# Scale rows of the first gate and up blocks spread behind the key projection and kept in SBUF

## The chip, the cores and the metric

The kernel runs on all 8 cores of one Trainium2 chip, each core with one item of the batch and its own copy of the weights' stream. The time is the device time of the slowest core in microseconds. A core has TensorE (matmuls and transposes, writing to PSUM), VectorE, ScalarE, GpSimd (POOL) and SyncE, which here only issues DMAs.

## What is computed

A transformer layer for 128 positions and a model width of 512. First cross attention: `x + attention(layernorm(x), ctx)` with 32 query heads, 8 key and value heads of 128 columns, rotary positions and a softmax. Then a feed-forward with quantised weights:

```python
rs = jnp.repeat(scales, group_size, axis=0)          # one row of scales per 128 weight rows
rz = jnp.repeat(zeros, group_size, axis=0)
w  = (imatrix - rz) * rs                             # gate, up: 512 x 1792; down: 1792 x 512
gate = silu(x @ gate_proj); up = x @ up_proj
return (gate * up) @ down_proj                       # x = layernorm of the first sum; added to it at the end
```

## The kernel before

All work is laid out by hand, engine by engine, with semaphores. SyncE streams the weights in chunks of four blocks (128 rows each) through nine slots of the tile `raw`, in this order: k 0 and 1, v 0 and 1, then q 0 to 7 interleaved with o 0 to 7, then gate and up 0 to 3 (448 columns each), then down 0 to 3. A slot is loaded again once its old chunk is used up or split.

**Attention.** ctx is turned by TensorE and copied to cT; k and v are projected with fp32 products (`product_of_whole`, L937). x arrives later; VectorE normalises it (L833) while TensorE is at v. For each of 8 groups there follow the query projection, rope (VectorE), scores, exponentials (ScalarE), the division (POOL, L443), the turned probabilities, the weighing of the values and the output projection. Later weights are split: w_hi, a rounding by ScalarE (L470), and w_lo = raw - w_hi, by VectorE for a chunk's first piece (L669) and by POOL for its second (L431). The output projection takes three products per piece: w_hi with o_hi (L976), w_hi with o_lo (L963), w_lo with o_hi (L970). o_hi is ScalarE's (L515), o_lo VectorE's (L797, PSUM minus SBUF).

**Scales of gate and up.** A gate or up block holds integers; VectorE multiplies each in place by its scales (`multiply`, L677 to L692), each row of scales spread over all 128 partitions. Three sources serve this. For 12 blocks (gate 0, up 0, gate 1: SPREAD_ORDER) TensorE spreads the row: a product of a one-hot column of `pick` with `scale_hl` (the rows of scales, high and low part) into a PSUM bank, which VectorE reads (`spread`, L989 to L1003). There are four banks; three spreads stand behind an output projection (L1140), four at L1147, five inside gate 0 and up 0 (L949). For the other five chunks (up 1 to up 3, COPIED_CHUNKS) a DMA first writes every fourth partition (`seed_scale_copy`), and when that has landed three DMAs within SBUF fill the rest (`spread_scale_copy`, L337). Two of these copies have a tile of their own (`scale_early`), three lie where attention's tiles were (`scale_middle`), so SyncE waits for the front of attention with them (`wait_front`, L366). The scales of down come in the same two hops (L372, L343), the second issued by ScalarE.

**VectorE's order late in attention** (L839 to L868): the low part of o 6 (piece 0), block 0 of gate 0 multiplied, the low part of o 7, block 1 multiplied, o_lo of the last group, block 2 multiplied, the low part of the zero points (L779). Then the first sum, x_in (L872), and the centred xn in two halves.

**The second normalisation, called the hole here.** Behind the last output product TensorE has four spreads, four transposes of the identity as fillers (`warm`, L1148), the turning of xn, two more fillers (L1151), and then gate 0 as soon as ScalarE has copied the first half of xT (L616). The feed-forward works on the centred row; the reciprocal deviation comes in at silu (L599) and at the hidden product (L901). ScalarE issues the second hop of the scales between its activations (L611, L635, L636, L639, L641).

Of the kernel before, what the change touches and what calls it, by code (L numbers as in the profile page):

```python
# [7 lines left out]
F32 = mybir.dt.float32  # L8
# [44 lines left out]
WARM = (12, 3, 4, 2)  # L53


SCALE_ROWS = 32
SCALE_LO = 64
# [18 lines left out]
SCALE_CYCLE, ZERO_CYCLE = 6, 7  # L76
# [54 lines left out]
COPIED_CHUNKS = [CHUNK[kind, j] for j in range(1, FC) for kind in ("gate", "up")][1:]  # L131
EARLY_COPIES, MIDDLE_COPIES = 2, 3
# [4 lines left out]
SPREAD_ORDER = [n for n, (p, i) in enumerate(FFN_BLOCKS[:DOWN_BLOCKS]) if p.chunk not in COPIED_CHUNKS]  # L137
# [19 lines left out]
def build(nc, io):  # L157
    with ExitStack() as top:  # L158
# [17 lines left out]
        scale_early = sb(top, "scale_early", [P, EARLY_COPIES, KT, FW])  # L176
# [19 lines left out]
        with ExitStack() as a:  # L196
            ctx_in = sb(a, "ctx_in", [P, DM])
            scales = sb(a, "scales", [SCALE_ROWS, FW])
# [19 lines left out]
        with ExitStack() as f:  # L218

            scale_middle = sb(f, "scale_middle", [P, MIDDLE_COPIES, KT, FW])  # L220
            scale_d = sb(f, "scale_d", [P, FT, DM])
# [46 lines left out]
        def scale_copy(n):  # L268

            return scale_early[:, n] if n < EARLY_COPIES else scale_middle[:, n - EARLY_COPIES]  # L270
# [22 lines left out]
        s_pick, s_scale, s_squares = sem("s_pick"), sem("s_scale"), sem("s_squares")  # L293
        s_scale_d = [sem(f"s_scale_d{n}") for n in range(len(DOWN_PARTS))]
# [41 lines left out]

        def spread_scale_copy(e, n):  # L337

            e.wait_ge(s_copied[n], 16)
            for r in range(1, SEED):  # L340
                e.dma_start(scale_copy(n)[r:P:SEED], scale_copy(n)[0:P:SEED]).then_inc(s_copied[n], 16)
# [11 lines left out]
        def _(sp):  # L353
            def load_rows():

                sp.dma_start(zero_rows[:, :, :], io["zero_rows"]).then_inc(s_rows, 16)
                sp.dma_start(scales[:, :], io["scales"]).then_inc(s_scales, 16)

            def seed_scale_copy(n):

                rows = io["scale_rows"][n].rearrange("(k n) -> k n", k=KT)
                sp.dma_start(scale_copy(n)[0:P:SEED], rows.unsqueeze(0).broadcast_to([P // SEED, KT, FW])
                             ).then_inc(s_copied[n], 16)

# [15 lines left out]
            sp.dma_start(ctx_in[:, :], io["ctx"]).then_inc(s_ctx, 16)  # L380
            for c in CHUNKS:
# [25 lines left out]
                if c is CHUNK["o", LAST]:  # L407
                    seed_scale_copy(0)
                    seed_scale_copy(1)
                if c is CHUNK["gate", 1]:  # L410
                    spread_scale_copy(sp, 0)
                    spread_scale_copy(sp, 1)
                if c is CHUNK["up", 1]:
                    wait_front()
                    for n in (2, 3, 4):
                        seed_scale_copy(n)
# [46 lines left out]
        def _(act):  # L463
# [84 lines left out]
            def scale_hi():  # L548

                act.wait_ge(s_scales, 16)  # L550
                nc.scalar.copy(scale_hl[0:SCALE_ROWS, :], scales[:, :]).then_inc(s_scale_hi, 1)

            act.preload_act_table_set("natural_log_exp_and_others")

            act.wait_ge(s_ctxT, 1)
            nc.scalar.copy(cT[:, :, :], ps[:, BANK_X, :].rearrange("p (t q) -> p t q", t=KT)).then_inc(s_c_sb, 1)
            seed_rstd(0)
# [6 lines left out]
            for t in CYCLES:  # L564
# [22 lines left out]
                if t + 1 == SCALE_CYCLE:  # L587
                    scale_hi()
# [22 lines left out]
            spread_scale_copy(act, 2)  # L611

            wait_projected(act, GROUPS - 1)
            for n in range(len(HALVES)):
# [18 lines left out]
            for n in range(2, COLUMN_BLOCKS):  # L633
                own_stack(n)
            spread_scale_copy(act, 3)  # L635
            spread_scale_copy(act, 4)  # L636
            silu(1)
            keep_hT(0)
            spread_down_scales(act, 0)  # L639
# [14 lines left out]
        def _(dve):  # L654
# [22 lines left out]
            def multiply(b):  # L677
# [4 lines left out]
                if b in SPREAD_ORDER:  # L682
                    dve.wait_ge(s_scale, SPREAD_ORDER.index(b) + 1)
                    factor = scale_bank(b)
                elif b < DOWN_BLOCKS:
# [97 lines left out]
            def scales_lo():  # L783

                low = slice(SCALE_LO, SCALE_PARTS)
                dve.wait_ge(s_scale_hi, 1)
                nc.vector.tensor_tensor(scale_hl[low, :], scales[:, :], scale_hl[0:SCALE_ROWS, :].bitcast(F32), ALU.subtract
# [531 lines left out]
```

## Time and profile before

| what | us |
|---|---|
| median of three runs (lowest, highest) | 143.79 (142.92, 144.48) |
| the profiled execution | 143.91 |
| its span, core 4, the slowest | 141.8 |
| spans of the eight cores | 139.5 to 141.8 |

The profile is of one execution on the slowest core, core 4. PE is TensorE's matmuls, PEld its weight loads, DVE VectorE, ACT ScalarE, POOL GpSimd, SP SyncE; a q behind the name marks what the engine only issues. L950 is line 950 of the kernel. Of a group of instructions the rows give the start, the time from the first start to the last end, the names of what is written and read, the shape and how many there are; a bracket tells how long the engine had idled before it and what ended the wait. The times of matmuls reach a little past the next one's start, as they are pipelined.

### The profile page before, as it was taken

The page shows a single profiled execution, that of the slowest core. Times are in us where ns is not written, and L with a number is a line of the kernel's source. Part 1 is how long each engine was busy: PE and PEld are TensorE (multiplying, and loading weights), DVE is VectorE, ACT ScalarE, POOL GpSimd, SP SyncE. Part 2 cuts the span into 40 slices and gives each one's busy share as a digit, 9 for nine tenths or more (in the row PEclk, how much of TensorE's full clock was granted, in tenths as well). Part 3 has the DMA queues.
Part 4 walks back from the last instruction along what each step waited for, and adds up shares of the span by engine and source line. Part 5 has one row for each costly group of instructions (what it writes and reads, how often), then busy time and mean ns, then how long its engine had stood idle before and what let it go on. Part 6 is the DMA issues. An engine that isn't in the chain of part 4 may idle for free.

```text
span 141.8 us, 1749 instructions; the slowest of 8 cores (139.5 to 141.8 us)
## 1 busy us (share of the span) xinstructions
PE 135.9 (96%) x530; PEld 86.1 (61%) x530; DVE 101.4 (71%) x178; ACT 64.2 (45%) x148; POOL 34.4 (24%) x47
## 2 busy tenths in 40 slices
PE   5999999999999999999999999999999999979992
PEld 5834434566668677786778767585655554533481
DVE  3000249858896999996989948999688877189931
ACT  3100024343849997838199998807431103101100
POOL 1000000000143657574516677810000000000000
PEclk9999999999999999999999999999999999999999
DMA  4999999999999999999999999999999999950002
GB/s 106 195 305 313 323 318 314 341 332 329 333 322 337 305 321 318 257 309 407 313 302 296 314 418 397 305 298 400 324 272 356 426 332 423 426 242 19 0 0 74
DMA packets 13721, 41.57 MB, mean 293 GB/s; under 512 B 1616, under 2 KB 6256, under 8 KB 13456
## 3 DMA queue, kind: packets, MB, share of 16 engines
q1 hardware_dynamic: 12848, 36.52, 80.1%
q10 hardware_dynamic: 864, 4.95, 8.4%
q8 instruction: 4, 0.07, 0.2%
q14 instruction: 5, 0.04, 0.1%
HBM read 35.00 MB, written 0.26 MB: 249 GB/s over the span
## 4 chain that ended last, share of the span: by engine, by line
PE 53%; DMA 27%; SPq 6%; DVE 3%; POOLq 2%; issue 2%; POOL 2%; ACT 1%; ACTq 1%; DVEq 0%
PE ps L950 19%; DMA scale_d<-in_down_scales 12%; DMA raw<-in_wv 9%; PE ps L1014 6%; DMA scale_d<-scale_d 6%; PE ps L970 6%; PE ps L963 6%; SPq L402 6%; PE ps L976 6%; PE ps L1060 5%; PE ps L1078 4%; PE ps L1210 2%; POOLq L158 2%; DVE raw L692 2%; POOL w_lo L431 2%
## 5 line engine op out<-in xcount | busy, mean ns | idle before, releaser
L950 PE MATMUL ps<-raw,xT 128*128 128x448 f32 x64 | 26.2, 542 | 0.3 <-ACT sg L599 0.2
L470 ACT CAST w_hi<-raw 128x1024 fp32r<-128x1024 f32 x22 | 22.1, 1045 | 2.0 <-DMA raw<-in_wq 2.0
L443 POOL TENSOR_SCALAR probs<-probs,recip 128x128 f32<-128x128 f32 x32 | 14.0, 457 | 32.6 <-DVE recip L792 32.6
L669 DVE TENSOR_TENSOR w_lo<-raw,w_hi 128x1024 fp32r<-128x1024 f32 x14 | 18.8, 1343 | 3.6 <-ACT w_hi L470 3.5
L431 POOL TENSOR_TENSOR w_lo<-raw,w_hi 128x1024 fp32r<-128x1024 f32 x8 | 19.5, 2440 | 5.6 <-ACT w_hi L470 5.6
L950 PE MATMUL ps<-raw,xnT 128*128 128x512 f32 x40 | 18.5, 592 | 0.0
L950 PEld LDWEIGHTS ps<-raw,xT 128*128 128x128 f32 x64 | 11.9, 190 | 9.6 <-issue 7.6
L950 PE MATMUL ps<-raw,cT 128*128 128x512 f32 x32 | 14.5, 601 | 0.2 <-DMA raw<-in_wv 0.2
L500 ACT ACTIVATE probs<-probs,neg_max 128x128 f32<-128x128 f32 x32 | 12.5, 396 | 1.7 <-DVE neg_max L768 1.7
L976 PE MATMUL ps<-w_hi,o_hi 128*128 128x512 f32 x32 | 12.5, 473 | 0.2 <-ACT o_hi L515 0.2
L950 PEld LDWEIGHTS ps<-raw,xnT 128*128 128x128 f32 x40 | 7.5, 189 | 6.8 <-issue 5.3
L702 DVE BATCH_NORM_STATS2 bn<-x_in 128x6 f32<-128x512 f32 x1 | 0.7, 695 | 14.4 <-DMA x_in<-in_x 14.4
L692 DVE TENSOR_TENSOR raw<-raw,scale_d 128x512 f32<-128x512 int32 x14 | 8.6, 683 | 3.3 <-DMA scale_d<-scale_d 3.3
L970 PE MATMUL ps<-w_lo,o_hi 128*128 128x512 f32 x32 | 10.6, 413 | 0.0
L950 PEld LDWEIGHTS ps<-raw,cT 128*128 128x128 f32 x32 | 5.7, 190 | 8.0 <-issue 4.7
L950 PE MATMUL ps<-raw,hT 128*128 128x512 f32 x20 | 9.4, 602 | 1.0 <-DVE raw L692 0.9
L963 PE MATMUL ps<-w_hi,o_lo 128*128 128x512 f32 x32 | 10.1, 398 | 0.0
L1060 PEld LDWEIGHTS ps<-kT,qT 128*128 128x128 f32 x64 | 8.3, 191 | 2.6 <-issue 2.4
L487 ACT COPY qT<-ps 128x512 f32<-128x512 f32 x8 | 4.7, 586 | 10.0 <-PE ps L1014 10.0
L750 DVE TENSOR_TENSOR roped<-roped,turned 128x512 f32<-128x512 f32 x10 | 8.7, 868 | 0.3
L605 ACT COPY hT<-ps 128x384 f32<-128x384 f32 (+1 forms) x4 | 2.1, 532 | 14.7 <-PE ps L1014 13.3
L1060 PE MATMUL ps<-kT,qT 128*128 128x128 f32 x64 | 8.4, 275 | 0.0
(110 smaller groups left out, 215.2 us busy)
## 6 DMA issues: line engine op xcount, KB each, us to landing
raw<-in_wq SPq DMA_DIRECT2D x16, 512.0 KB, 17.7
raw<-in_wo SPq DMA_DIRECT2D x16, 512.0 KB, 19.6
raw<-in_gate_w SPq DMA_DIRECT2D x8, 448.0 KB, 15.4
raw<-in_up_w SPq DMA_DIRECT2D x8, 448.0 KB, 14.9
raw<-in_down_w SPq DMA_DIRECT2D x6, 512.0 KB, 20.4
scale_d<-scale_d ACTq DMA_DIRECT2D x6, 448.0 KB, 8.0
raw<-in_wk SPq DMA_DIRECT2D x4, 512.0 KB, 8.1
scale_middle<-scale_middle ACTq DMA_DIRECT2D x9, 224.0 KB, 8.3
```

The source lines that it names most:

```text
L431: nc.gpsimd.tensor_tensor(split_of(w_lo, p), raw_of(p), split_of(w_hi, p).bitcast(F32), ALU.subtract).then_inc(s_lo_pool, 1)
L443: nc.gpsimd.tensor_scalar(probs[:, g % 2, h, :], probs[:, g % 2, h, :], recip[:, g % 2, h:h + 1], 1.0, ALU.mult, ALU.mult).then_inc(s_norm, 1)
L470: nc.scalar.copy(split_of(w_hi, p), raw_of(p)).then_inc(s_hi, 1)
L500: nc.scalar.activation(probs[:, g % 2, h, :], probs[:, g % 2, h, :], ACT.Exp, scale=-1.0, bias=neg_max[:, g % 2, h:h + 1], accum_out=exp_s ...
L669: nc.vector.tensor_tensor(split_of(w_lo, p), raw_of(p), split_of(w_hi, p).bitcast(F32), ALU.subtract).then_inc(s_lo, 1)
L692: nc.vector.tensor_tensor(block, block.bitcast(I32), factor, ALU.mult).then_inc(s_mul, 1)
L750: nc.vector.tensor_tensor(out, out, turned[:, :, :], ALU.add).then_inc(s_rope, 1)
L950: last = nc.tensor.matmul(out, left[WHOLE][:, p.first + i, :], raw_of(p)[:, i, :], start=(start and i == 0), stop=(stop and i == p.blocks ...
L963: last = nc.tensor.matmul(out, left[LO][:, p.first + i, :], r_hi[:, i, :], start=False, stop=(stop and i == p.blocks - 1))
L970: last = nc.tensor.matmul(out, left[HI][:, p.first + i, :], r_lo[:, i, :], start=False, stop=(stop and i == p.blocks - 1))
L976: nc.tensor.matmul(out, left[HI][:, p.first + i, :], r_hi[:, i, :], start=(start and i == 0), stop=False)
L1060: last = nc.tensor.matmul(ps[:, BANK_SC, h * SEQ:(h + 1) * SEQ], qT[:, g % 2, h, :], kT[:, g, :], start=True, stop=True)
```

## The change

Eight of the twelve spreads move to the front. Behind each of the eight K blocks TensorE spreads one row of scales of gate 0 or up 0 into one of three banks, and ScalarE copies it to the SBUF tile `scale_kept`, which takes the room of `scale_early`. The DMA of the scales stands second in SyncE's queue, and the high and low parts of the rows are made at the start. VectorE's multiplications for gate 0 and up 0 read `scale_kept`. Only gate 1's four rows are spread in the hole, and none behind an output projection or in gate 0 and up 0. All five copied chunks now lie in tiles of the second half: SyncE seeds three behind the loads of gate 2, ScalarE the last two (gate 3, up 3) behind the last output projection; the second hops of up 1 and gate 2 are issued by SyncE behind gate 3, those of up 2 and gate 3 by ScalarE behind the stacks, that of up 3 behind keep_hT(0). The fillers in the hole are products of xT_hi with multiplied weights of gate 0.

```diff
-SCALE_CYCLE, ZERO_CYCLE = 6, 7
+ZERO_CYCLE = 7
-COPIED_CHUNKS = [CHUNK[kind, j] for j in range(1, FC) for kind in ("gate", "up")][1:]
-EARLY_COPIES, MIDDLE_COPIES = 2, 3
+KEPT_CHUNKS = [CHUNK["gate", 0], CHUNK["up", 0]]
+SPREAD_CHUNKS = [CHUNK["gate", 1]]
+MIDDLE_COPIES = 3
+LATE_COPIES = len(COPIED_CHUNKS) - MIDDLE_COPIES
+KEPT_BANKS = (0, 2, 5)
...
-        scale_early = sb(top, "scale_early", [P, EARLY_COPIES, KT, FW])
+        scale_kept = sb(top, "scale_kept", [P, len(KEPT_CHUNKS), KT, FW])
...
             sp.dma_start(ctx_in[:, :], io["ctx"]).then_inc(s_ctx, 16)
+            sp.dma_start(scales[:, :], io["scales"]).then_inc(s_scales, 16)
...
-                if c is CHUNK["o", LAST]:
-                    seed_scale_copy(0)
-                    seed_scale_copy(1)
-                if c is CHUNK["gate", 1]:
+                if c is CHUNK["gate", 2]:
+                    wait_front()
+                    for n in range(MIDDLE_COPIES):
+                        seed_scale_copy(sp, n)
+                if c is CHUNK["gate", 3]:
                     spread_scale_copy(sp, 0)
                     spread_scale_copy(sp, 1)
-                if c is CHUNK["up", 1]:
-                    wait_front()
-                    for n in (2, 3, 4):
-                        seed_scale_copy(n)
...
+            def keep_scale(n):
+
+                act.wait_ge(s_spread, n + 1)
+                nc.scalar.copy(kept_scale(n), kept_bank(n)).then_inc(s_kept, 1)
+
             act.preload_act_table_set("natural_log_exp_and_others")
 
+            scale_hi()
             act.wait_ge(s_ctxT, 1)
             nc.scalar.copy(cT[:, :, :], ps[:, BANK_X, :].rearrange("p (t q) -> p t q", t=KT)).then_inc(s_c_sb, 1)
+            for n in range(len(KEPT_ORDER)):
+                keep_scale(n)
...
-            spread_scale_copy(act, 2)
 
             wait_projected(act, GROUPS - 1)
+            act.wait_ge(s_zlo, 1)
+            for n in range(MIDDLE_COPIES, len(COPIED_CHUNKS)):
+                seed_scale_copy(act, n)
...
+            spread_scale_copy(act, 2)
             spread_scale_copy(act, 3)
-            spread_scale_copy(act, 4)
             silu(1)
             keep_hT(0)
+            spread_scale_copy(act, 4)
             spread_down_scales(act, 0)
...
+                elif b in KEPT_ORDER:
+                    dve.wait_ge(s_kept, KEPT_ORDER.index(b) + 1)
+                    factor = kept_scale(KEPT_ORDER.index(b))
...
+                    if p.chunk.kind == "k":
+                        spread_kept(p.chunk.index * KT + p.first + i)
...
+            def spread_kept(n):
+
+                if n == 0:
+                    pe.wait_ge(s_pick, 1)
+                    pe.wait_ge(s_scale_lo, 1)
+                wait_pos(pe, s_kept, n + 1 - len(KEPT_BANKS))
+                row = len(SPREAD_ORDER) + n
+                nc.tensor.matmul(kept_bank(n), pick[:, row:row + 1].broadcast_to([SCALE_PARTS, P]), scale_hl[:, :],
+                                 start=True, stop=True).then_inc(s_spread, 1)
...
+            def warm_with_weights(columns):
+
+                pe.wait_ge(s_mul, 1)
+                nc.tensor.matmul(ps[:, BANK_GATE, 0:columns], xT_hi[:, 0, :].bitcast(F32),
+                                 raw_of(CHUNK["gate", 0].pieces[0])[:, 0, 0:columns], start=True, stop=True)
...
-            spread_to(SCALES_EARLY)
...
-            spread_to(SCALE_LEAD + SCALES_EARLY)
-            warm(WARM[2])
+            spread_to(DOWN_BLOCKS)
+            warm_with_weights(DM // 2)
             turn_x_half(0, BANKS_X[0])
             turn_x_half(1, BANKS_X[1])
-            warm(WARM[3], BANK_GATE)
+            warm_with_weights(P)
```

## Rows read from the trace of the kernel before

**Rows 1.** The page of core 4: span, busy times, and the DMA engines in 40 slices.
```profile
span 141.8 us, 1749 instructions; the slowest of 8 cores (139.5 to 141.8 us)
...
PE 135.9 (96%) x530; PEld 86.1 (61%) x530; DVE 101.4 (71%) x178; ACT 64.2 (45%) x148; POOL 34.4 (24%) x47
...
DMA  4999999999999999999999999999999999950002
```

**Rows 2.** Spans of the cores: us from first to last instruction, mean granted clock.
```profile
core 0: 140.1 us, clock 1.000
```

**Rows 3.** Chain of waits of core 4, in order of time: start us, us, what.
```profile
97.74 17.35 DMA scale_d<-in_down_scales
...
116.26 8.13 DMA scale_d<-scale_d
```

**Rows 4.** Chain of waits of core 0, from 84 us on: start us, us, what.
```profile
86.05 0.62 PE ps L1002 x3
...
95.05 0.44 PE ps L1092 x4
...
98.89 0.20 PE ps L1002
...
124.25 2.58 PE ps L950 x6
```

**Rows 5.** Timeline of core 4, TensorE at k and v: start us, us, engine, line, operation.
```profile
7.56 10.64 PE L950 MATMUL ps<-raw,cT 128*128 128x512 f32 x24
18.41 2.84 PE L950 MATMUL ps<-raw,cT 128*128 128x512 f32 x6 [0.22 <-DMA raw<-in_wv]
```

**Rows 6.** Timeline of core 2, TensorE at v.
```profile
14.72 6.28 PE L950 MATMUL ps<-raw,cT 128*128 128x512 f32 x14 [0.32 <-DMA raw<-in_wv]
```

**Rows 7.** Timeline of core 4, VectorE beside POOL and without it, within attention.
```profile
38.34 2.03 POOL L443 TENSOR_SCALAR probs<-probs,recip 128x128 f32<-128x128 f32 x3 [17.19 <-DVE recip L792]
38.83 1.30 DVE L669 TENSOR_TENSOR w_lo<-raw,w_hi 128x1024 fp32r<-128x1024 f32 x1 [0.58 <-ACT w_hi L470]
...
60.72 2.39 POOL L431 TENSOR_TENSOR w_lo<-raw,w_hi 128x1024 fp32r<-128x1024 f32 x1
...
62.08 1.57 DVE L750 TENSOR_TENSOR roped<-roped,turned 128x512 f32<-128x512 f32 x1
...
69.60 0.69 DVE L750 TENSOR_TENSOR roped<-roped,turned 128x512 f32<-128x512 f32 x1
```

**Rows 8.** Timeline of core 4, the end of attention, 86 to 96 us.
```profile
86.98 2.48 POOL L431 TENSOR_TENSOR w_lo<-raw,w_hi 128x1024 fp32r<-128x1024 f32 x1 [0.87 <-ACT w_hi L470]
87.13 0.62 DVE L692 TENSOR_TENSOR raw<-raw,ps 128x448 f32<-128x448 int32 x1
87.26 0.30 PEld L970 LDWEIGHTS ps<-w_lo,o_hi 128*128 128x128 f32 x2 [0.39 <-DVE w_lo L669]
...
87.88 2.67 DVE L669 TENSOR_TENSOR w_lo<-raw,w_hi 128x1024 fp32r<-128x1024 f32 x1
...
90.08 2.71 POOL L431 TENSOR_TENSOR w_lo<-raw,w_hi 128x1024 fp32r<-128x1024 f32 x1 [0.62 <-ACT w_hi L470]
...
91.00 0.68 DVE L797 TENSOR_TENSOR o_lo<-ps,o_hi 128x512 fp32r<-128x512 f32 x1
...
91.95 0.64 PE L963 MATMUL ps<-w_hi,o_lo 128*128 128x512 f32 x2
...
93.99 0.69 DVE L872 SCALAR_TENSOR_TENSOR x_in<-ps,x_in 128x512 f32<-128x512 f32 x1 [0.18 <-PE ps L970]
...
95.66 0.65 ACT L616 COPY xT<-ps 128x256 f32<-128x256 f32 x2 [3.78 <-PE ps L1014]
```

**Rows 9.** Timeline of core 4, ScalarE's queue, the second hop of the down scales.
```profile
115.11 1.87 ACTq L348 DMA_DIRECT2D scale_d<-scale_d  x3
```

**Rows 10.** Core 5 by half microseconds: stretch, us, PE busy (x), granted clock, DMA share, GB/s.
```profile
137.00:137.50 0.50, 0.22 (x2) 1.00 0.36 121
...
139.00:139.50 0.50, 0.00 (x0) 0.85 0.05 16
```

## What the change should do to the time

> **What bounds the kernel now.** I read the page first, then the spans of the cores, then the chain of waits of the slowest core and of one at the lower end, and last the timelines of three stretches. The page: TensorE is busy for 96% of the span, and the DMA engines are full from the second of the 40 slices to the 35th [rows 1]. Both are close to a bound. The spans reach from 139.5 to 141.8 us [rows 1]; core 0 has 140.1 at a granted clock of 1.000 [rows 2]. The two chains tell why the cores differ. On core 4 (141.8 us) the scales of the down weights come last: their second hop, copies within SBUF, lands at 116.26 + 8.13 = 124.39, and the first down product follows it [rows 3]. On core 0 the chain is TensorE alone from the second normalisation to the end; the down products start at 124.25 and nothing is waited for [rows 4]. So most cores go by TensorE's own sequence, the slowest by about 1.2 us of DMA on top, and the sum must be made for both kinds.
>
> **The front.** Eight spread products (96x448, fp32r) now stand behind the eight K blocks. One costs 0.20 us on TensorE: three take 0.62, a single one 0.20 [rows 4]. Eight are 1.64 us. Core 4 runs 24 matmuls of 0.43 us from 7.56, 10.3 us, and then starts the next weights at 18.41, when their DMA has landed [rows 5]: 0.5 us of slack in 10.85. So 1.64 - 0.5 = 1.1 us of the spreads is not hidden there. Core 2 waits for a V weight at 14.72, behind the K blocks, and had waits between them [rows 6]; there the spreads fit and cost nothing. Ends of this term: 0 and 1.1, and 1.1 on cores 0 and 4, which matter. From 18.4 on TensorE has no gap to give it back. The eight PSUM copies on ScalarE fall into its idle time before the first variance, the three banks leave each copy the time of two K blocks, and VectorE's low half of the scales is made while it waits for x. The DMA of the scales, 12 rows, now stands ahead of the K weights; one small transfer more in front of a queue that is full can cost 0 to 0.4 us (one issue of SP's), and I take 0.1.
>
> **Late in attention.** The three spreads behind the sixth output group go (0.62 us). They hid a wait: the low-weight product behind them still stood 0.39 us for VectorE's w_lo [rows 8], and without them it stands a full 1.0. Gain 0, at most 0.1. The casts of the scales (ScalarE, VectorE) leave cycles in which TensorE did not wait, so 0 as well.
>
> **The hole: where the sum turns.** The first multiplications of gate 0 are issued by VectorE between its attention work: one ahead of lo(o7), one ahead of the last o_lo, one behind it. Before, each reads raw (SBUF) and a PSUM bank: 0.62 us, even beside a POOL subtraction that runs from 86.98 to 89.46 [rows 8]. After, each reads two SBUF tensors. The trace shows what such an operation does beside POOL: the rope sum takes 0.69 us alone, and 1.57 when it starts at 62.08 inside a POOL subtraction that runs from 60.72 to 63.11; it ends 0.54 behind POOL's end [rows 7]. lo(o7) does the same at 87.88: 2.67 us [rows 8]. So, on the clock of core 4 before:
> - the first multiplication, issued at 87.2, ends about 0.45 behind POOL's 89.46, at 89.9;
> - lo(o7), until now held to 90.55 by the same POOL operation, runs from 89.9 to 91.1. POOL's last subtraction, ready at 90.08, then starts at 91.1 and ends at 93.4 (it took 2.71 before, with the wait);
> - the second multiplication meets it. Who goes first? At 38.83 a VectorE subtraction came in between POOL's normalisations, which follow each other without a gap, three in 2.03 us with it [rows 7]: the one that waits gets the turn. Here POOL has waited since 90.08, so POOL goes first, and the multiplication ends at 93.8;
> - the last o_lo (0.68 us, from PSUM), behind it in VectorE's queue, ends at 94.5 and not at 91.7. TensorE's low-of-left product waits for it: four more groups of 0.46 us (that one and the three of the second piece) end at 96.35, and x_in + out starts there and not at 93.99 [rows 8].
>
> Cost 2.4 us, on every core, as the order is the same. If VectorE gets the turn, o_lo ends at 92.2, but the third multiplication meets POOL until 93.85 and the low zero points behind it end at about 95.4: cost 1.4. If nothing is held the cost is 0. If POOL goes ahead of lo(o7) already, 2.6. Ends: 0 and 2.6; I take 2.4.
>
> The Trainium skill ("SBUF — State Buffer", Who interferes with whom) says that a VectorE instruction with two SBUF inputs and a GpSimd one that reads SBUF exclude each other for the whole instruction; the trace's 1.57 us agree. By a reading in which the two only share bandwidth the hole would cost near 0, which is the first rival below.
>
> The dummies are two weight products of 256 and 128 columns in place of four and two transposes, of which four take 0.44 us [rows 4]; an fp32 product of 512 columns takes two matmuls of 0.43 [rows 5], so one of 256 about 0.43 in all; cost 0. The granted clock is 1.000 over core 0's span [rows 2], so there is nothing for them to win back. ScalarE's two new DMA issues (0.62 us each [rows 9]) stand ahead of the xT copies: 1.24 us against the 1.67 from x_in to the first copy [rows 8]; hidden, 0.1 over if an issue takes 0.9.
>
> **The feed-forward.** Five spreads fewer in gate 0 and up 0, such as the one at 98.89: 5 x 0.20 = 1.0 us off TensorE's chain [rows 4]. VectorE's multiplications are off the path there; 0.
>
> **The DMA.** The bytes are the same but for 35 KB. Two seeds move to ScalarE behind attention, and the copies of up 3 behind keep_hT(0), two thirds of a MB that used to land ahead of the down seeds. So those land up to 2 us earlier, but ScalarE issues up 3's copies first, and the down copies queue behind them. With 8 us from issue to landing [rows 3], as the down copies have that ScalarE issues from 115.11 on, three in 1.87 us [rows 9], up 3's copies may come up to 1.5 us late for VectorE, which runs ahead of TensorE, and cost TensorE 0 to 0.5; I take 0. The down copies land at 125 to 126. With TensorE itself 2.4 us late, they are not what it waits for any more: the change spends core 4's 1.2 us of waiting.
>
> **The sum.** Core 0: 140.1 + 1.1 + 0.1 + 2.4 - 1.0 = 142.7. Core 4: its TensorE sequence alone would reach the down products at about 124.1; 124.1 + 2.6 = 126.7, against 125.3 now, hence 141.8 + 1.4 = 143.2. Seeds that land earlier free ScalarE sooner ahead of gate 3, so I take 142.9 for the slowest core, between the two: +1.1. The profiled execution is 143.91 us (2.1 over its span), the median of the three runs 143.79. So 145.0.
>
> **Rivals.**
> - *VectorE isn't held, and the late DMA gets shorter*: for it, a multiplication reads int32 and no row shows that form beside POOL; against it, every operation with two SBUF inputs in the trace is held. Then core 0 has 140.1 + 1.2 - 1.0 = 140.3, core 4 is down at 140.7 if the down copies land by 123.5, as seeds 2 us earlier allow, and the time is 140.7 + 2.1 = 142.8: faster. It decides against my forecast when the hole grows by less than 1 us. Chance 0.20.
> - *VectorE gets the turn*: hole 1.4, 1.0 less than in the sum, time 144.0. For it, the two VectorE operations stand back to back; against it, the row at 38.83. Chance 0.18.
> - *The clock falls in the hole*: TensorE would stand idle from about 91.9 to 94.5, 2.5 us. Core 5's TensorE stops at 137.22 and its clock falls from 2.4 to 1.2 GHz within the half microsecond from 139.0 [rows 10], a little over 2 us later. If it falls on one core, each microsecond at the lower level costs 0.5 us; no row shows a rise, and with 4 to 6 us of it the time is 147 to 148. Against it, core 5 needed an idle engine, and the stall is hardly longer. Chance 0.12.
> [...]
>
> **How the numbers follow.** My forecast has 0.44, with a range of its own from 144.2 to 146.2; other mishaps on the slow side have 0.06. A measurement can tell about 1% here, so the bounds are 142.35 and 145.23. Faster: half of the first rival and a little, 0.12. Slower: a bit under half of the forecast, the clock and the mishaps, 0.42. Same: 0.46. The range 142.7 to 147.5 leaves out the lower part of the first rival and half of the clock case, 2 in 10 together.
>
> **What would show it.** The multiplications that read scale_kept: the first two over 2 us in the timeline, beside POOL's w_lo; o_lo of the last group late; x_in near 97.4 on core 4 (93.99 + 1.1 + 2.4). K and V: the wait before 18.41 gone and TensorE late by 1 us at 21. The spreads of gate 0 and up 0 gone from the chain. I am wrong if multiplications beside POOL take 0.6 us, if the first down product starts before 125 on core 4, or if a core's clock is below 1 in the hole.

## The result, and the profile after

The changed kernel takes 148.05 us (median of six runs, 147.38 to 150.37) against 144.01 for the kernel before beside it: the ratio is 1.0273, with a 95% interval from 1.0216 to 1.0329. It is slower by 4 us. The forecast was 145.0 with a range up to 147.5, so the time lies above the range. In some executions, whatever the kernel, the cores of a die have a lower clock throughout and the time is some per cent longer: the ratios leave these out, the medians in us do not.

The page of the profiled execution (148.24 us; core 5, the slowest), for comparison with [rows 1]; the columns are the same:

```profile
span 146.2 us, 1749 instructions; the slowest of 8 cores (142.9 to 146.2 us)
PE 136.1 (93%) x528; PEld 86.2 (59%) x528; DVE 102.1 (70%) x178; ACT 68.7 (47%) x156; POOL 34.9 (24%) x47
PE   5669999999999999999999999669999999989992
PEclk9999999999999999999999999978999999999999
DMA  3799999999999999999999999998998999970002
```

The line PEclk is the first thing to look at: it has 7 and 8 in two slices (3.65 us each), between 95 and 102 us, where the kernel before had a full clock. The view of the cores says on how many this happened, for comparison with [rows 2]:

```profile
core 1: 144.1 us, clock 1.000
...
core 3: 142.9 us, clock 1.000
core 4: 144.2 us, clock 0.988
core 5: 146.2 us, clock 0.988
...
core 7: 143.5 us, clock 1.000
```

Five cores of eight (0, 2, 4, 5 and 6) have 0.988; in the four executions that the ratio uses it is 19 of 32 that have 0.986 to 0.988. Cores 1, 3 and 7 kept the full clock and are still 2.7 to 3.9 us over the 140.2 of the median core before. So there is more than one cause, and the place to look for the first is the hole. VectorE and POOL there on core 5, timeline (start, time from first start to last end, engine, line, operation, out<-in, count, idle time before and its releaser), for comparison with [rows 8]:

```profile
87.83 1.26 DVE L692 TENSOR_TENSOR w_lo<-raw,w_hi 128x1024 fp32r<-128x1024 f32 x1 [0.25 <-ACT w_hi L483]
89.01 2.81 DVE L718 TENSOR_TENSOR raw<-raw,scale_kept 128x448 f32<-128x448 int32 x1
91.74 1.21 DVE L692 TENSOR_TENSOR w_lo<-raw,w_hi 128x1024 fp32r<-128x1024 f32 x1
92.87 2.78 DVE L718 TENSOR_TENSOR raw<-raw,scale_kept 128x448 f32<-128x448 int32 x1
95.58 0.68 DVE L824 TENSOR_TENSOR o_lo<-ps,o_hi 128x512 fp32r<-128x512 f32 x1
96.18 0.61 DVE L718 TENSOR_TENSOR raw<-raw,scale_kept 128x448 f32<-128x448 int32 x1
...
88.82 2.50 POOL L444 TENSOR_TENSOR w_lo<-raw,w_hi 128x1024 fp32r<-128x1024 f32 x1 [0.81 <-ACT w_hi L483]
91.96 3.21 POOL L444 TENSOR_TENSOR w_lo<-raw,w_hi 128x1024 fp32r<-128x1024 f32 x1 [0.64 <-ACT w_hi L483]
```

The first two multiplications take 2.81 and 2.78 us and the third, with POOL idle, takes 0.61. Each of the long ones ends about 0.5 us behind POOL's operation (91.82 against 91.32, 95.65 against 95.17). From the start of POOL's operation at 88.82 to the end of o_lo at 96.26 it is 7.44 us; on core 4 before it was 4.69 (86.98 to 91.67).

What follows on TensorE is a stall of 2.3 us, and behind it two cores differ. First core 5, then core 3, timeline of TensorE:

```profile
96.31 1.05 PE L992 MATMUL ps<-w_hi,o_lo 128*128 128x512 f32 x2 [2.30 <-DVE o_lo L824]
97.16 1.05 PE L1005 MATMUL ps<-w_hi,o_hi 128*128 128x512 f32 x2
98.01 1.05 PE L992 MATMUL ps<-w_hi,o_lo 128*128 128x512 f32 x2
...
99.72 1.08 PE L1037 MATMUL ps<-scale_hl,pick 96*128 96x448 f32 x4
```

```profile
95.77 0.73 PE L992 MATMUL ps<-w_hi,o_lo 128*128 128x512 f32 x2 [2.32 <-DVE o_lo L824]
96.34 0.62 PE L1005 MATMUL ps<-w_hi,o_hi 128*128 128x512 f32 x2
96.80 0.62 PE L992 MATMUL ps<-w_hi,o_lo 128*128 128x512 f32 x2
...
97.71 0.98 PE L1037 MATMUL ps<-scale_hl,pick 96*128 96x448 f32 x4
```

The same groups follow each other every 0.85 us on core 5 and every 0.46 on core 3, though the stalls are alike, 2.30 and 2.32 us. The windows of two microseconds on core 5 show the level itself (after each busy time stands the number of instructions; the last three columns are the granted clock, the DMA share and GB/s):

```profile
94.00:96.00 2.00, 0.01 (x1) 0.00 (x0) 2.00 (x2) 0.00 (x0) 1.17 (x1) 1.00 1.05 420
96.00:98.00 2.00, 1.69 (x4) 1.32 (x5) 1.94 (x3) 0.00 (x0) 0.00 (x0) 0.63 1.01 374
98.00:100.00 2.00, 2.00 (x6) 1.60 (x5) 0.04 (x1) 0.00 (x0) 0.00 (x0) 0.51 0.99 377
100.00:102.00 2.00, 2.00 (x12) 1.45 (x11) 1.97 (x6) 0.42 (x2) 0.00 (x0) 1.00 0.52 162
```

TensorE idled for 2.3 us and then ran at 0.51, that is at 1.2 GHz, until about 100 us, when it was back at 2.4. x_in starts 3.70 us behind the end of o_lo on core 5 (99.96 against 96.26) and 2.20 on core 3: the lower clock costs 1.5 us on a core that has it.

The third place is the end of the feed-forward. ScalarE and its issues on core 5, first before, then after, for comparison with [rows 9]; behind the latter VectorE's wait on the same core:

```profile
110.37 0.48 ACT L605 COPY hT<-ps 128x384 f32<-128x384 f32 x1 [2.90 <-PE ps L1014]
112.90 1.74 ACTq L348 DMA_DIRECT2D scale_d<-scale_d  x3
```

```profile
115.60 0.48 ACT L625 COPY hT<-ps 128x384 f32<-128x384 f32 x1 [2.91 <-PE ps L1049]
115.61 1.74 ACTq L364 DMA_DIRECT2D scale_late<-scale_late  x3
117.38 1.87 ACTq L371 DMA_DIRECT2D scale_d<-scale_d  x3
...
128.92 2.50 DVE L718 TENSOR_TENSOR raw<-raw,scale_d 128x512 f32<-128x512 int32 x4 [2.01 <-DMA scale_d<-scale_d]
```

Before, ScalarE was done with the copy of hT at 110.85 and then stood for the seeds of the down scales, which landed at 112.88. After, the seeds landed at 111.23, but the copy of hT waits for a late TensorE until 115.60, the copies of up 3 are issued next, and those of the down scales only at 117.38, 4.5 us later than before. TensorE, itself late, waits for them again. The chain of waits of core 5 goes through the third of them, as that of core 4 did before [rows 3]; from issue to landing it took 10.19 us, on core 4 before 8.13:

```profile
118.64 10.19 DMA scale_d<-scale_d
129.53 1.89 DVE raw L718 x3
```

The table gives, for the traces used below, the median over the eight cores of stretches read in the timelines, in us. "First K" is the start of the first K product, and V the start of the first value product of the second chunk, which stands behind twelve blocks; "hole" runs from the start of POOL's w_lo for o 7 to the end of the last o_lo; "to x_in" from there to the start of x_in; "gate" from the first product of gate 0 to the first hidden block; "ff" from there to the first down product (19.85 where TensorE doesn't wait for the down scales).

| kernel | first K | V | hole | to x_in | gate | ff | span |
|---|---|---|---|---|---|---|---|
| before | 7.06 | 18.41 | 4.69 | 2.30 | 7.86 | 19.86 | 140.2 |
| after | 7.88 | 19.89 | 7.42 | 3.42 | 6.84 | 20.26 | 144.5 |
| e2, before with the source alone | 7.25 | 18.31 | 7.40 | 3.38 | 7.86 | 19.86 | 143.8 |
| e3b, four products in the stall | 7.60 | 19.60 | 7.43 | 2.22 | 6.84 | 20.73 | 143.9 |
| e4, one spread in place of eight | 7.85 | 18.94 | 7.43 | 3.42 | 6.84 | 20.43 | 144.1 |
| e1, multiplications deferred | 8.06 | 20.09 | 4.62 | 2.91 | 7.12 | 20.64 | 142.1 |
| e6, e1 with the old order of copies | 7.58 | 19.93 | 4.62 | 2.90 | 7.12 | 19.85 | 140.9 |
| e9a, before with the scale DMA first | 7.94 | 19.06 | 4.70 | 2.29 | 7.86 | 19.86 | 141.0 |
| e9b, e6 with the front spread out | 7.34 | 19.56 | 4.62 | 2.91 | 7.12 | 19.86 | 140.9 |

(Gate 0 starts 2.04 to 2.10 us behind the start of x_in on most cores, and up to 3.13 on cores with the lower clock.)

### The profile page after: what moved, and what is told of

Same layout as the page of the kernel before. It is cut to its first block, busy times and chain, and to the rows that moved or that the text cites. A ratio compares the mean times of both kernels' runs of the same rounds, so it can differ in the third digit from the quotient of the medians.

```text
span 146.2 us, 1749 instructions; the slowest of 8 cores (142.9 to 146.2 us)
## 1 busy us (share of the span) xinstructions
PE 136.1 (93%) x528; PEld 86.2 (59%) x528; DVE 102.1 (70%) x178; ACT 68.7 (47%) x156; POOL 34.9 (24%) x47
## 4 chain that ended last, share of the span: by engine, by line
PE 73%; DMA 11%; DVE 7%; issue 3%; ACTq 2%; ACT 1%; SPq 1%; DVEq 0%
PE ps L976 33%; DMA scale_d<-scale_d 7%; PE ps L992 7%; PE ps L1049 6%; PE ps L999 6%; PE ps L1005 6%; PE ps L1097 5%; DMA raw<-in_wk 5%; DVE raw L718 4%; PE ps L1115 4%; PE ps L1252 2%; PE ps L1023 1%; ACTq L364 1%; ACTq L371 1%; DVE w_lo L692 1%
## 5 line engine op out<-in xcount | busy, mean ns | idle before, releaser
L976 PE MATMUL ps<-raw,xT 128*128 128x448 f32 x64 | 25.7, 542 | 0.1
L444 POOL TENSOR_TENSOR w_lo<-raw,w_hi 128x1024 fp32r<-128x1024 f32 x8 | 20.1, 2507 | 5.6 <-ACT w_hi L483 5.6
L692 DVE TENSOR_TENSOR w_lo<-raw,w_hi 128x1024 fp32r<-128x1024 f32 x14 | 17.4, 1240 | 2.4 <-ACT w_hi L483 2.3
L976 PE MATMUL ps<-raw,cT 128*128 128x512 f32 x32 | 15.4, 594 | 2.3 <-DMA raw<-in_wk 2.3
L1005 PE MATMUL ps<-w_hi,o_hi 128*128 128x512 f32 x32 | 13.1, 490 | 0.6 <-ACT w_hi L483 0.3
L992 PE MATMUL ps<-w_hi,o_lo 128*128 128x512 f32 x32 | 11.0, 427 | 2.3 <-DVE o_lo L824 2.3
L999 PE MATMUL ps<-w_lo,o_hi 128*128 128x512 f32 x32 | 11.1, 428 | 0.0
L718 DVE TENSOR_TENSOR raw<-raw,scale_kept 128x448 f32<-128x448 int32 x8 | 9.2, 1162 | 0.0
```

The source lines that it names most:

```text
L444: nc.gpsimd.tensor_tensor(split_of(w_lo, p), raw_of(p), split_of(w_hi, p).bitcast(F32), ALU.subtract).then_inc(s_lo_pool, 1)
L692: nc.vector.tensor_tensor(split_of(w_lo, p), raw_of(p), split_of(w_hi, p).bitcast(F32), ALU.subtract).then_inc(s_lo, 1)
L718: nc.vector.tensor_tensor(block, block.bitcast(I32), factor, ALU.mult).then_inc(s_mul, 1)
L976: last = nc.tensor.matmul(out, left[WHOLE][:, p.first + i, :], raw_of(p)[:, i, :], start=(start and i == 0), stop=(stop and i == p.blocks ...
L992: last = nc.tensor.matmul(out, left[LO][:, p.first + i, :], r_hi[:, i, :], start=False, stop=(stop and i == p.blocks - 1))
L999: last = nc.tensor.matmul(out, left[HI][:, p.first + i, :], r_lo[:, i, :], start=False, stop=(stop and i == p.blocks - 1))
```

## The experiments

The theory after the traces: two VectorE multiplications held beside POOL (2.7 us), the clock that falls in the stall they cause (1.5 us on the cores on which it falls), and the down scales' copies, tied to TensorE by their new place. The rival for each is that the lateness comes from the front, or that DMA sets the end anyway.

**The source of two multiplications alone (e2).** In the kernel before (x_in stands in for the scales of two blocks, so the result leaves these out):

```diff
-                    factor = scale_bank(b)
+                    factor = x_in[:, 0:FW] if b in (0, 1) else scale_bank(b)
```

> The kernel before with one thing changed: the first two multiplications of gate 0 take their factor from an SBUF tensor (x_in, 448 columns; the factor's values are thus not the scales) and not from the PSUM bank. Same instructions, same order. Theory: both last 2.8 us and not 0.61, the last o_lo comes 2.7 us later, the stall of TensorE ahead of the low-of-left product is about 2.3 us and on some cores the granted clock falls behind it (1 to 1.5 us more). Some of it is hidden by the wait for the down scales that the slow cores have already; time 146 to 147.5 against 144. Rival (the source doesn't matter, the changed kernel is late for its front and its DMA): multiplications 0.6, time 144.

Measured: 147.77 us, ratio 1.0255 (1.0181 to 1.0328). Core 1, VectorE and then TensorE:

```profile
87.00 2.81 DVE L692 TENSOR_TENSOR raw<-raw,x_in 128x448 f32<-128x448 int32 x1
89.73 1.21 DVE L669 TENSOR_TENSOR w_lo<-raw,w_hi 128x1024 fp32r<-128x1024 f32 x1
90.87 2.78 DVE L692 TENSOR_TENSOR raw<-raw,x_in 128x448 f32<-128x448 int32 x1
93.57 0.68 DVE L797 TENSOR_TENSOR o_lo<-ps,o_hi 128x512 fp32r<-128x512 f32 x1
94.17 0.60 DVE L692 TENSOR_TENSOR raw<-raw,ps 128x448 f32<-128x448 int32 x1
```

```profile
94.30 1.22 PE L963 MATMUL ps<-w_hi,o_lo 128*128 128x512 f32 x2 [2.34 <-DVE o_lo L797]
```

Everything of the changed kernel's hole is there: 2.81 and 2.78, the stall of 2.34, the slower TensorE on five cores. Where the factor lies (SBUF or PSUM) accounts for as much time as the whole change costs; the change's later front (1.06 us at the hole, see below) and the spreads saved in gate 0 and up 0 (1.02 us), both absent in e2, about cancel. The time is a little above the 146 to 147.5 that I expected. The wait for the down scales did absorb a part, as it vanished (19.86 in the table), but the slowest core, at 145.0, had lost the clock and gained nothing from that.

**The change without the early multiplications (e1).** None ahead of the last o_lo, one behind it, the others behind xn:

```diff
-                if t == GROUPS + 1:
-                    multiply_to(SCALES_EARLY - 1)
...
-                if t == GROUPS:
-                    multiply_to(1)
                 if t == GROUPS + 1:
-                    multiply_to(SCALES_EARLY)
+                    multiply_to(1)
```

> The changed kernel with the early multiplications of gate 0 moved: none ahead of lo(o7) and the last o_lo, one behind that o_lo, the others behind the two halves of xn. Theory (VectorE is held beside POOL's w_lo, and the stall that follows lets the clock fall): the last o_lo ends within 5.0 us of the start of POOL's w_lo for o7 (7.4 in the changed kernel, 4.7 before), the granted clock is 1.000 on all cores, x_in starts 2.3 us behind that o_lo on every core; the time falls by 2.7 for the multiplications and 1 to 1.4 for the clock, to about 144.3. Rival (the hole grows because everything ahead of it is late): o_lo still comes 7 us behind POOL's start, time 147 to 148.

Measured: 145.4 us over all its runs, ratio 1.0090 (1.0043 to 1.0137). The hole is 4.62 us, the clock of the profiled execution 0.999 or 1.000 on all eight cores (another execution had one core at 0.988), the spans 141.7 to 142.7. So this gives back 2.6 us of the 3.9 (0.0183 x 144). What is left over stands in the stretches behind: x_in starts 2.9 us behind o_lo and not 2.3, since the one multiplication behind o_lo met POOL as well (1.79 us) and pushed the low zero points and x_in, here VectorE on core 4:

```profile
92.78 1.79 DVE L718 TENSOR_TENSOR raw<-raw,scale_kept 128x448 f32<-128x448 int32 x1
94.60 1.15 DVE L805 TENSOR_TENSOR zs<-zero_rows,zs 32x960 fp32r<-32x960 f32 x1
95.78 0.69 DVE L894 SCALAR_TENSOR_TENSOR x_in<-ps,x_in 128x512 f32<-128x512 f32 x1
```

and TensorE waits for the down scales (20.64 against 19.85). The expectation, 2.3 us to x_in and 144.3 us, had neither.

**The clock by itself (e3, e3b).** Filler products in the stall, the multiplications left as they are:

```diff
                     if left_lo:
+                        if left_lo == (s_o_lo, GROUPS):
+                            for _ in range(4):
+                                warm_with_weights(DM // 2)
                         pe.wait_ge(*left_lo)
```

> The changed kernel with four fp32 products of 256 columns (raw of gate 0 by xT_hi, into the bank that the dummies use) placed ahead of the wait for the last o_lo, 1.7 us of work in a stall of 2.3. Theory (the idle TensorE lets the clock fall; the fall costs 1.4 us on each core that has it): granted clock 1.000 on all eight cores, x_in 2.2 us behind the last o_lo everywhere, not 3.6 to 3.8; time 146.6 to 147. Rival (the down scales' copies set the end, so the clock costs nothing): clock 1.000 and time 148.

The edit met two waits, one for each piece of the last output product, so the second four fillers stood behind the stall and cost 1.9 us. Measured: 149.24 us, 1.0401 (1.0314 to 1.0489); the clock 1.000 on seven cores. It says that fillers keep the clock, and nothing on its price. e3b has the fillers ahead of the first wait alone (`and left_last` added):

> The changed kernel with four fp32 products of 256 columns ahead of the wait for the last o_lo, this time once only (in e3 the edit met two waits: eight products, of which the second four, 1.9 us, stood behind the stall and were paid in full). Theory (the fall costs 1.4 us on each core that has it): granted clock 1.000 on all cores, x_in 2.2 us behind the last o_lo on each, the undisturbed cores unchanged at 143 to 143.5 us of span, and the slowest at 144 to 144.5 by the down scales; time 146.5. Rival (the clock's loss is hidden by the wait for the down scales): 148.

Measured: 146.66 us, ratio 1.0214 (1.0163 to 1.0264). Core 5, TensorE:

```profile
93.41 1.89 PE L1133 MATMUL ps<-raw,xT_hi 128*128 128x256 f32 x8
95.91 0.74 PE L996 MATMUL ps<-w_hi,o_lo 128*128 128x512 f32 x2 [0.61 <-DVE o_lo L825]
...
96.96 0.62 PE L996 MATMUL ps<-w_hi,o_lo 128*128 128x512 f32 x2
```

The wait for o_lo ends where it did, but the idle part is 0.61 us, the groups come every 0.47 to 0.58, and x_in is 2.23 us behind o_lo on the median core. In the trace this is worth 1.5 us to each core that had lost its clock; in the time 0.85 (0.0059 x 144), as the stretch to the first down product grew from 20.26 to 20.73: the wait for the down scales took a part of the gain. The intervals of after and e3b overlap, so the time alone doesn't separate them, and 0.85 is rough. The clocks do: in the four executions one core of 32 is below 0.99, against 19 of 32.

**The order of the second hops (e6).** e1 with ScalarE's copies where the kernel before had them:

```diff
             zero_point_hi_again()
+            spread_scale_copy(act, 2)
...
-            spread_scale_copy(act, 2)
             spread_scale_copy(act, 3)
+            spread_scale_copy(act, 4)
             silu(1)
             keep_hT(0)
-            spread_scale_copy(act, 4)
```

> e1 with ScalarE's second hops in the order of the kernel before: up 2's copies ahead of the wait for the last output product, up 3's ahead of silu(1), so that nothing of the scales stands between keep_hT(0) and the copies for the down scales. Theory (the change tied these copies to TensorE's sequence, and up 3's stand in front of the down copies): down copies issued at 111.7 and not 113.5, third landing at 123.5 or earlier and not 124.6 to 125.4, hid of the third pair without the wait for up 2's scale that some cores of e1 have; TensorE's wait ahead of the first down product 0 to 0.5 us and not 1.2 to 2.4; time 143.5 to 144 against 145.0 of e1. Rival (the queue's transfers are what is slow, not their issue): landings unchanged, time 145.

> The kernel of e6 once more, beside the three above on one chip, since only one of its executions could be compared: 143.8, cores from 140.3 to 141.8 us, TensorE ahead of the first down product without a wait on most cores. If it comes out at 145, e1 and e6 are the same and the order of the second hops is worth nothing.

Measured: in the first series 143.81 us in the profiled execution and 150.78 as the median of five, of which the ratio can use one; in the second series 143.97, ratio 1.0004 (0.9966 to 1.0042), against 1.0090 (1.0043 to 1.0137) for e1. The two intervals only just fail to meet, so the traces must carry it. VectorE on core 0, e1 first, then e6:

```profile
124.74 2.50 DVE L718 TENSOR_TENSOR raw<-raw,scale_d 128x512 f32<-128x512 int32 x4 [2.25 <-DMA scale_d<-scale_d]
```

```profile
122.18 2.50 DVE L718 TENSOR_TENSOR raw<-raw,scale_d 128x512 f32<-128x512 int32 x4 [0.30 <-DMA scale_d<-scale_d]
```

The copies were issued at 112.08 and not at 113.73 and VectorE's wait shrank by 2 us; "ff" is 19.85 on the median core and not 20.64. Behind the first down product TensorE waits once more for multiplied weights in e1, here on core 0, e1 first, then e6:

```profile
128.56 3.99 PE L972 MATMUL ps<-raw,hT 128*128 128x512 f32 x8
```

```profile
128.04 3.60 PE L972 MATMUL ps<-raw,hT 128*128 128x512 f32 x8
```

From the first down product to the end it is 16.43 us in e1 and 15.96 in e6 on the median core. The two stretches make 0.79 + 0.47 = 1.26 us, as much as the time says: the order costs 1.2 us (0.0086 x 144), and with it put right and the multiplications deferred the change is even with the kernel before.

**The front (e4, e9a, e5b).** e4 has one spread in place of eight (`if n > 0: return` in `spread_kept`, and ScalarE's eight copies read the one bank):

> The changed kernel with one spread product behind the K blocks in place of eight; ScalarE still makes its eight copies, all from that one bank (so seven of the kept scales are not the real ones). Theory (seven spreads of 0.20 us are all on TensorE's path in the front): the first value product of the second chunk comes 1.4 us earlier behind the first K product, and so does all behind it, time 146.7 to 147. Rival (the weights' arrival takes over): the first of the waits for V comes back, the front gains 0.5 or less, time 147.5 to 148.

Measured: 147.14 us, 1.0261 (1.0201 to 1.0322). V is 0.95 us earlier by the medians, between the 1.4 of the theory and the 0.5 of the rival. On core 3 the first K product starts at 7.87 in both traces; after first, then e4:

```profile
16.44 6.17 PE L976 MATMUL ps<-raw,cT 128*128 128x512 f32 x14
```

```profile
18.88 2.84 PE L976 MATMUL ps<-raw,cT 128*128 128x512 f32 x6 [0.26 <-DMA raw<-in_wv]
```

In the first row V is the ninth product, at 16.44 + 8 x 0.43 = 19.88; in the second it is at 18.88, and a part of the gain went into a wait for its weights. The time can't be told from the changed kernel's; in the profiled execution seven cores, and not five, had the lower clock. e9a moves only the DMA of the scales, in the kernel before, from the zero-point rows to the place behind ctx:

> The kernel before with one DMA moved: the scale rows (28 KB more or less) are issued right behind ctx and ahead of the K weights, as in the changed kernel; no spread is added. Theory (that small transfer itself delays the first K weights by 1 us and all the weights behind by less): first K product at 7.8 by the median of the cores against 7.0, first value product of the second chunk at 18.8 to 19.3 against 18.35, time 144.5 to 145. Rival (only the added TensorE work makes the front late): 7.0, 18.35 and 144.0.

Measured: 144.08 us, 0.9984 (0.9947 to 1.0021). The first K product comes at 7.94 and not 7.06, V at 19.06 and not 18.41: the small transfer (here 32 rows, 56 KB; the expectation names too few) delays the first K product by 0.9 us and V by 0.65, as the theory had it. The time doesn't move, as the theory did not have it: the two slowest cores (141.8 and 141.9) are those that wait for the down scales, and by the interval the small transfer costs at most 0.3 us of time. e5b is e1 with that DMA behind the first K chunk's weights, and with two spreads behind each of the last four K blocks:

> e1 with the DMA of the 12 scale rows issued behind the first K weights, the high half of the scales made behind the copy of ctx^T, and the eight spreads behind the four blocks of the second K chunk, two behind each. Theory (that one transfer ahead of the K weights delays them by 0.5 us or more): the first K product starts at 7.0 to 7.4 and not 7.8 to 8.2 by the median of the cores, the first value product of the second chunk at 18.9 and not 19.7; e1's end is set by DMA, so 0.3 to 0.8 of it shows: time 144.4. Rival (the weights' arrival scatters from run to run by as much and has nothing to do with that transfer): the first K product at 7.8, time 145.0.

Measured: 145.42 us, 1.0101 (1.0050 to 1.0153), no better than e1. On core 2 the first K product was at 6.88, but then:

```profile
13.64 1.02 PE L973 MATMUL ps<-raw,cT 128*128 128x512 f32 x2
14.10 0.98 PE L1021 MATMUL ps<-scale_hl,pick 96*128 96x448 f32 x2
14.92 1.02 PE L973 MATMUL ps<-raw,cT 128*128 128x512 f32 x2
```

A block with its two spreads takes 1.28 us, with TensorE busy for all of it, where a block and one spread took 1.06 in the changed kernel. The first of these blocks had waited for its own weights until 11.00, so the earlier start brought nothing: V is at 20.04 on the median core, against 20.09 in e1.

**A version that beats both (e8, e9b, e9c).** e8 joins e5b's front, the old order of copies, all multiplications behind xn, and transposes as dummies again:

> All four at once, for a version that beats both: no multiplication of gate 0 ahead of x_in + out (so the dummies are the transposes of before, which wait for none), second hops in the order of before, scale DMA behind the first K weights. By the terms: e1's 145.0, less 0.6 for x_in that starts 2.3 and not 2.9 behind the last o_lo, less 1.2 for the down scales, less 0.5 for the front: 142.7, against 144.0 of before, as the five spreads gone from the feed-forward (1.0) leave. Rival (the DMA engines' total sets the end): 144.

Measured: 147.22 us as the median of all executions, ratio 1.0048 (1.0009 to 1.0086), slightly slower than before. e9b is e6 with the scale DMA behind the first K chunk and single spreads behind the blocks of the second K and the first V chunk; e9c is e9b with e8's multiplications and dummies:

> e6 (deferred multiplications, second hops in the order of before) with the scale DMA behind the first K chunk's weights, and the eight spreads one behind each block of the second K chunk and of the first V chunk, ahead of the wait for the last V weights. Theory: the first K product at 7.0, spreads in time that TensorE spends waiting for V, first value product of the second chunk at 18.8 and not 19.5, time 143.3. Rival (in e5b two spreads at a time were held by their copies, and the weights' landing sets the rest anyway): 19.4 as in e6, time 143.8.

> e9b with the multiplications of gate 0 all behind xn and transposes as dummies (as e8 had). By the terms 0.5 less than e9b, as x_in starts 2.4 and not 2.9 behind the last o_lo: 142.8. Rival (the down scales' copies set the end): as e9b.

Measured: 143.79 us, 0.9983 (0.9948 to 1.0018), and 144.32 us, 1.0023 (0.9988 to 1.0058). Both are even with the kernel before. In e9c x_in starts 2.38 us behind o_lo, 0.5 less than in e9b, but gate 0 takes 7.65 and not 7.12, as it now waits for multiplications that were put off: the time moved from one stretch to the next. V is at 19.56 in e9b, as its rival had it, and not at 18.8. None of the three came to the 142.7 to 143.3 that I expected, and no version was faster than before by more than its interval.

## Why the prediction missed

Against its own steps:

- **Front, +1.1 on cores 0 and 4, none on 1 and 2; DMA +0.1.** Forecast 1.2 at V, measured 1.48 on the median core (19.89 and not 18.41). The spreads were about as dear as forecast: seven of them are 0.95 us at V (e4). But they are paid on every core. In after, V stands 12.0 us behind the first K product on seven of eight cores, TensorE without a gap; the slack that cores 1 and 2 had before was that of an early first K product. The DMA was mis-sized: put at 0.1, it delays the first K product by 0.9 and V by 0.65 when it is alone (e9a).
- **"From 18.4 on TensorE has no gap to give it back."** It has, on most cores. From V to the start of POOL's w_lo for o 7 it was 68.5 to 69.6 us before and is 68.4 after on each core, so of the 1.48 us only 1.06 reach the hole (88.30 against 87.24). That the front as a whole came out near 1.2 there is luck: one term too small, and a gap overlooked. In the time neither e4 nor e9a shows.
- **Late attention, 0.** It holds: the shortest such stretch before, 68.5, has the three spreads and is longer by about 0.1.
- **The hole, +2.4.** The mechanism was right in each step: the first multiplication held to 0.5 behind POOL, POOL with the turn before the second, the third one free. Measured +2.73 (7.42 against 4.69), and the source alone makes it in e2 (7.40). The rivals in which VectorE isn't held, or gets the turn, are out. The Trainium skill ("SBUF — State Buffer", Who interferes with whom) has the two-input VectorE instruction and the reading GpSimd one exclude each other, and that who issues first decides; by that rule, the trace agrees: 2.81 us beside POOL, 0.61 without. The term was too small by 0.3.
- **The clock: put among the rivals with a chance of 0.12.** This step failed. It was dismissed because core 5 before had idled a little over 2 us [rows 10] and the new stall "is hardly longer". That was the very reason to expect it: the forecast itself made a stall of 2.5 us on every core, and the rows showed a fall after about as much idle time. In the runs the stall of 2.3 us took the clock on 19 cores of 32 (after; 17 of 24 in e2), and since the slowest of eight sets the time, a fall on some cores is nearly a fall for all. It is also one of the three signs of being wrong that the forecast named, and the one that came. Where I expected 4 to 6 us at 1.2 GHz it was about 3.5 (half of the clock for 3.5 us makes the 0.012 that the mean over 146.2 us lacks), worth 1.5 on the core and 0.85 in the time (e3b).
- **Feed-forward, -1.0.** Right: gate 0 and up 0 take 6.84 and not 7.86.
- **The down copies "land at 125 to 126", and "the change spends core 4's 1.2 us of waiting".** This step failed too. The third copy of the first half landed at 125.55 to 128.82, and on six cores TensorE's way to the first down product was still 0.2 to 1.1 us longer than the 19.85. Before, ScalarE issued these copies when their seeds had landed (112.90 on core 5), a time that a late TensorE didn't set, and had been free for 2 us (since 110.85). After the change the seeds landed at 111.23, but the issues stand behind a copy of hT that waits for TensorE, and behind up 3's. A delay of TensorE now delays the copies by as much, and can't use up the wait for them. The cost is 1.2 us (e1 against e6).

By the measured terms: 145.0 + 0.3 for the hole + 0.85 for the clock + 1.2 for the copies = 147.35, and 0.7 us of the 148.05 stay unexplained; the intervals (0.8 us to either side of the ratio) are as wide as that. The traces close better. Between the medians of before and after it is 1.06 at POOL's w_lo + 2.73 in the hole + 1.12 to x_in - 0.06 from there to gate 0 - 1.02 in gate 0 and up 0 + 0.40 in ff + 0.19 from there to the end = 4.42 us, against 4.28 between the median spans.

## What to carry to other kernels

Moving a factor from PSUM to SBUF can put its reader in POOL's way (2.8 us here in place of 0.6); look at what POOL does in the stretches where the reader runs before the move is taken for free. When a forecast itself makes a new stall on TensorE, like the 2.3 us here, the clock belongs into the sum and not among the mishaps, above all with eight cores, of which the slowest counts. And a wait for a DMA absorbs a delay only if the DMA's issue doesn't hang on the engine that is delayed: follow the issuing queue back before you spend a wait. Last, measure a stretch of TensorE between products, not between weight loads: in the changed kernel the load for V starts at 19.46 on the median core and the product at 19.89, but before, where both waited for the weights, they start at 18.35 and 18.41. Between loads the front would look 0.4 us better than it is.

## What was not expected of the hardware

- Equal stalls had opposite outcomes for the clock in one execution of after: 2.32 us on core 2, which fell to 1.2 GHz, and 2.32 on core 3, which didn't; 2.30 on core 5 fell and 2.34 on core 1 didn't. What decides between them no run here shows. With the idle part at 0.61 us (e3b) all eight cores of the profiled execution kept 0.999 or 1.000, though one of its four executions had a core at 0.988.
- POOL had the turn over a VectorE operation that was ready. The forecast had that from one row; here it is all 32 cores of after, e2, e3b and e4: the second multiplication took 2.78 to 2.80 us beside POOL's second w_lo, which had been issued 0.9 us earlier.
- Scale rows issued ahead of the K weights delay the first K product, whether they are 12 (21 KB) or 32 (56 KB, e9a). Its median over the cores lies between 7.58 and 8.06 us in the eight traces that have them there, and between 6.94 and 7.43 in the six that don't. The issue itself takes SyncE 0.42 to 0.49 us.
